# Cross attention on one core: where the pairs of score maxima of the next head stand in each block of four key tiles

### What does this kernel compute?

```python
q = (query @ Wq.T).reshape(B, Tq, N_HEADS, HEAD_DIM).transpose(0, 2, 1, 3)
k = (context @ Wk.T).reshape(B, Tkv, N_KV_HEADS, HEAD_DIM).transpose(0, 2, 1, 3)
v = (context @ Wv.T).reshape(B, Tkv, N_KV_HEADS, HEAD_DIM).transpose(0, 2, 1, 3)
k = jnp.repeat(k, groups, axis=1)
v = jnp.repeat(v, groups, axis=1)
scores = jnp.einsum('bhqd,bhkd->bhqk', q, k) / scale
attn = jax.nn.softmax(scores, axis=-1)
out = jnp.einsum('bhqk,bhkd->bhqd', attn, v)
```

### What was edited?

The plans of the blocks 1 to 6 are new. Each of them now has two pairs, both at place 8, that is after the last scores and ahead of the first weighted sum; blocks 1, 3 and 5 have four singles where they had six. The blocks 2, 4 and 6 had their second pair at place 10, between the second and the third weighted sum. The second of the two pairs goes to S[0], the banks that held the scores of tiles T and T+2: it waits for the exponential of tile T+2 in place of a reduction in MX, and the next block's first scores wait for its reduction. On VectorE the two reductions stand behind each other, ahead of the sum of tile T+3. Block 0 (one pair each at places 9 and 11) and block 7 keep their plans.

```diff
-PLANS = (((3, 4), (9, 11)), ((1, 2, 3, 4, 5, 6), (8,)), ((1, 2, 3, 4, 5, 6), (8, 10)), ((1, 2, 3, 4, 5, 6), (8,)),
-         ((1, 2, 3, 4, 5, 6), (8, 10)), ((1, 2, 3, 4, 5, 6), (8,)), ((1, 2, 3, 4, 5, 6), (8, 10)), ((1, 2, 3, 4), ()))
+PLANS = (((3, 4), (9, 11)), ((1, 2, 4, 5), (8, 8)), ((1, 2, 3, 4, 5, 6), (8, 8)), ((1, 2, 4, 5), (8, 8)),
+         ((1, 2, 3, 4, 5, 6), (8, 8)), ((1, 2, 4, 5), (8, 8)), ((1, 2, 3, 4, 5, 6), (8, 8)), ((1, 2, 3, 4), ()))

+def in_scores(b):
+    two = tiles_at(b)[1]
+    return two[1][1] if len(two) == 2 and two[0][0] == two[1][0] else None

-            def reduce_pair(g, i):
+            def reduce_pair(g, i, scores=False):
                 dve.wait_ge(mx_filled, reduced(g) + i + 2)
                 c, u = divmod(i, QT)
-                src = (MX, ACC)[i // 2 % 2] if g == 0 else MX
+                src = S[0] if scores else (MX, ACC)[i // 2 % 2] if g == 0 else MX
                 nc.vector.tensor_reduce(mpart[:, c, u:u + 2], src[:], AX.X, ALU.max).then_inc(mx_reduced, 2)

                     for _, i in two[:1]:
                         reduce_pair(g + 1, i)
+                    if g + 1 < KV and in_scores(b) is not None:
+                        reduce_pair(g + 1, in_scores(b), True)
...
                     for _, i in two[1:]:
-                        reduce_pair(g + 1, i)
+                        if i != in_scores(b):
+                            reduce_pair(g + 1, i)

-                pe.wait_ge(mx_reduced, reduced(g) + max(i + n - 2, 0))
+                if n:
+                    pe.wait_ge(mx_reduced, reduced(g) + max(i + n - 2, 0))

-            def fill_pair(g, i):
+            def fill_pair(g, i, scores=None):
                 c, u = divmod(i, QT)
                 if g == 0:
                     if i >= 4:
                         pe.wait_ge(mx_reduced, i - 2)
+                elif scores is not None:
+                    fill_waits(g, i, 0)
+                    pe.wait_ge(probs_ready, scores + 1)
                 else:
                     fill_waits(g, i, 2)
-                dst = (MX, ACC)[i // 2 % 2] if g == 0 else MX
+                dst = S[0] if scores is not None else (MX, ACC)[i // 2 % 2] if g == 0 else MX

                     if T >= 2:
                         pe.wait_ge(probs_ready, T - 1)
+                    if g + 1 < KV and t % 4 == 0 and t and in_scores(t // 4 - 1) is not None:
+                        pe.wait_ge(mx_reduced, reduced(g + 1) + in_scores(t // 4 - 1) + 2)

                     for p, i in two:
                         if p == here:
-                            fill_pair(g + 1, i)
+                            fill_pair(g + 1, i, g * KT + 4 * b + 2 if i == in_scores(b) else None)
```

### What does the profiler show before the change?

How to read it: one execution, slowest core, us unless ns; L and a number is a source line. 1 busy time by engine, 2 the same in 40 slices (tenths; PEclk the granted TensorE clock), 3 DMA queues, 4 the chain that set the end, 5 groups by cost and what they waited for, 6 DMA issues and landing times.

```text
span 530.2 us, 7141 instructions
## 1 busy us (share of the span) xinstructions
PE 502.0 (95%) x2547; PEld 327.8 (62%) x2547; DVE 356.1 (67%) x577; ACT 290.8 (55%) x493; POOL 321.7 (61%) x211
## 2 busy tenths in 40 slices
PE   5999989999999999999999999999998777899997
PEld 4778765655655546555555455656476443689996
DVE  3388894886766888857978842533444999326886
ACT  2867734443557745467856454445536886143552
POOL 2423535777778998978999969575769200002551
PEclk9999999999999999999999999999999577999999
DMA  6222002000000000000000442000092000015300
GB/s 218 80 79 80 1 1 91 1 0 2 0 2 0 1 1 0 1 0 2 1 1 1 159 192 126 0 0 2 20 362 95 0 2 1 1 40 173 90 22 21
DMA packets 16251, 24.79 MB, mean 47 GB/s; under 512 B 1622, under 2 KB 12504, under 8 KB 15832
## 3 DMA queue, kind: packets, MB, share of 16 engines
q1 hardware_dynamic: 16216, 24.34, 13.6%
HBM read 24.01 MB, written 0.33 MB: 46 GB/s over the span
## 4 chain that ended last, share of the span: by engine, by line
PE 84%; DVE 6%; ACT 3%; DMA 3%; issue 1%; SPq 1%; POOL 0%; DVEq 0%; ACTq 0%
PE ACC L1147 22%; PE S L1136 13%; PE S L1137 11%; PE MX L1041 6%; PE ACC L1344 5%; PE S L1311 5%; PE S L1078 4%; PE MX L1055 4%; PE S L1090 4%; DMA sw_sb<-sw_dram 2%; PE S L1011 2%; PE MX L1267 2%; DVE mpart L765 1%; SPq L373 1%; ACT ex L653 1%
## 5 line engine op out<-in xcount | busy, mean ns | idle before, releaser
L437 POOL TENSOR_TENSOR sum_p<-sum_p,probs 128x512 f32<-128x512 f32 (+1 forms) x123 | 220.0, 1789 | 47.9 <-ACT probs L579 34.1
L579 ACT ACTIVATE probs<-S 128x1024 f32<-128x1024 f32 x128 | 129.7, 1026 | 124.2 <-PE S L1137 118.8
L1147 PE MATMUL ACC<-probs,V 128*64 128x512 f32 x512 | 120.2, 601 | 0.0
L771 DVE TENSOR_REDUCE mpart<-MX 128x1 f32<-128x512 f32 x126 | 86.8, 691 | 31.0 <-PE MX L1041 30.2
L1136 PE MATMUL S<-Q,K 128*128 128x512 f32 x256 | 106.6, 416 | 0.5 <-ACT probs L579 0.4
L1137 PE MATMUL S<-Q,K 65*128 65x512 f32 x256 | 101.2, 395 | 0.0
L765 DVE TENSOR_REDUCE mpart<-MX 128x2 f32<-128x1024 f32 x49 | 59.9, 1222 | 19.1 <-PE MX L1055 16.9
L1136 PEld LDWEIGHTS S<-Q,K 128*128 128x128 f32 x256 | 48.5, 189 | 38.5 <-issue 25.1
L1147 PEld LDWEIGHTS ACC<-probs,V 128*64 128x64 f32 x512 | 32.6, 136 | 58.6 <-issue 51.8
L817 DVE TENSOR_TENSOR ACC<-ACC,probs 128x512 f32<-128x512 f32 x65 | 45.0, 693 | 31.4 <-ACT probs L579 31.2
L1137 PEld LDWEIGHTS S<-Q,K 65*128 65x128 f32 x256 | 48.4, 189 | 9.1
(11 more groups left out here) (205 smaller groups left out, 875.4 us busy)
## 6 DMA issues: line engine op xcount, KB each, us to landing
w_sb<-w_dram SPq DMA_DIRECT2D x2, 4096.0 KB, 13.9
raw<-ctxT_dram SPq DMA_DIRECT2D x8, 512.0 KB, 3.6
spread<-cw_scratch SPq DMA_DIRECT2D x32, 128.0 KB, 3.0
sw_sb<-sw_dram SPq DMA_DIRECT2D x2, 1024.0 KB, 15.0
wq_sb<-wq_dram SPq DMA_DIRECT2D x1, 1024.0 KB, 5.5
wo_sb<-wo_dram SPq DMA_DIRECT2D x1, 1024.0 KB, 5.2
awk_sb<-awk_dram SPq DMA_DIRECT2D x2, 512.0 KB, 5.2
awq_sb<-awq_dram SPq DMA_DIRECT2D x1, 512.0 KB, 3.9
```

The costliest lines, as they stand in the source:

```text
L437: nc.gpsimd.tensor_tensor(total[:, cols], total[:, cols], probs[:, T % RING, cols], op=ALU.add).then_inc(psum_added, 1)
L579: nc.scalar.activation(probs[:, T % RING], S[T % 2].rearrange("p u q -> p (u q)"), ACT.Exp, scale=XSCALE).then_inc(probs_ready, 1)
L771: nc.vector.tensor_reduce(mpart[:, c, u:u + 1], MX[:, i % 2, :], AX.X, ALU.max).then_inc(mx_reduced, 1)
L1147: last = mm(ACC[HD * b:HD * b + HD, 0, :], V[:, t, g * HD:g * HD + HD], probs[:, T % RING, b * 512:b * 512 + 512], start=(t == 0), stop=(t ...
```

### How long did it take before?

| | |
|---|---|
| time, median of 3 runs | 532.39 us |
| the profiled execution: its own time | 532.05 us |
| the profiled execution: its span | 530.2 us |
| PE busy | 502.0 us (95%) |
| DVE busy | 356.1 us (67%) |
| ACT busy | 290.8 us (55%) |
| POOL busy | 321.7 us (61%) |
| share of the chain of waits: PE | 84% |
| share of the chain of waits: DVE | 6% |
| rough scores, singles: L1041, x126 | 50.1 us, 398 ns of one |
| rough scores, pairs: L1055, x98 | 24.6 us, 496 ns of one |
| reductions of singles: DVE L771, x126 | 86.8 us, 691 ns of one |
| reductions of pairs: DVE L765, x49 | 59.9 us, 1222 ns of one |

### What was expected?

TensorE was taken to bound the stretch where the change acts. Gains of 9 x 0.36 + 9 x 0.14 = 4.5 us, less 0.3 us for GpSimd and VectorE, gave 528.2 us, range 526.9 to 530.6 us.

### What happened to the run time?

The kernel now needs 0.88% less time.

The changed kernel takes 528.27 us (median of 4 runs, 526.80 to 529.72), the kernel before beside it 532.38 us. The ratio is 0.9912 with a 95% interval of 0.9896 to 0.9929, that is 3.8 to 5.5 us less. The profiled execution took 526.80 us, its span is 525.0 us (before: 532.05 and 530.2).

The account below looks back on a forecast made before the run.

Parts of the forecast that it names:

- that pair's price: Blocks 2, 4 and 6: a pair amid the weighted sums costs 0.60 us, block 2's 9.93 us against block 3's 9.33 us.
- a pair behind another pair: Second of two pairs back to back: costs 0.24 us where nothing holds it, saving 0.36 us in blocks 2, 4, 6.
- no wait: Blocks 2, 4 and 6: the second pair hardly waits for the exponential of tile T+2, expected to end near the first pair's start.
- the estimated wait of 0.1 us: Blocks 1, 3 and 5: the second pair comes a single earlier and loses 0.1 us, leaving 0.14 us gained per block.
- the term that was mis-sized: Block 1, counted like blocks 3 and 5: two singles go, one pair comes, 0.1 us lost, 0.14 us gained.
- What was taken off for GpSimd and VectorE: 0.3 us off the whole gain: GpSimd, with 9.32 us of work for blocks of 9.2 to 9.6 us, and VectorE may slow them.
- the sum of 4.5 us: Blocks 1 to 6 of three heads: 9 x 0.36 + 9 x 0.14 us gained, before the 0.3 us taken off.

### Why was the prediction right, and which terms were off?

It forecast 528.2 us and a gain; 528.27 us was measured, 4.1 us less than before.

**The main cause: changes of matmul shape.** The prediction took the difference between a block with a pair amid its weighted sums (9.93 us) and one without (9.33 us) as that pair's price, 0.60 us, and a pair behind another pair as one matmul step, 0.24 us, so that moving it would save 0.36 us. That was right: blocks 2, 4 and 6 went from 9.92 to 9.58 us, 0.34 us each, and with these blocks changed alone the kernel took 529.78 us against 533.41 us. (The 0.24 us came from 5.34 us over 22 matmuls and so holds the two longer steps at the ends of that run; the plain step is 0.23 us.) The prediction did not say why the pair was dear. TensorE leaves the matmul shape of the weighted sums (128 rows x 64 columns of the array) for that of the pair (64 rows x 128 columns) and comes back to it, and each change costs it about 0.18 us. With both pairs one weighted sum later, which adds one change and nothing else, these blocks took 9.73 us; with the second pair at its old place but free of its wait for VectorE they took 9.93 us, and the kernel as long as before (ratio 0.9998, 0.9977 to 1.0019). A run of 16 sums takes 3.58 us and one of 8 takes 1.87 us, so cutting the run in two costs 0.16 us. A pair by itself takes 0.43 us where it adds 0.23 us behind another pair, which is 0.20 us more. Together they make the 0.35 us. The steps between starts show where it lies: from the last scores to the first pair 0.32 us (257.52 to 257.84), from the first scores of a block to the next matmul 0.34 us (262.08 to 262.42), where neighbours of one shape stand 0.23 us apart. So do scores that use 128 and 65 rows in turn: that difference of shape is free. The Trainium skill, in "TensorEngine Tiling (Array Packing)", section "Key Properties", says that a change of tiling mode drains the TensorE. The traces agree with it in that each change costs time, 0.15 to 0.20 us.

**The second pair needs banks of its own.** The prediction counted on no wait where the second pair comes behind the exponential of tile T+2. In block 2 that exponential ends near 257.8 us, the first pair starts at 257.84 us and the second at 258.17 us, one pair's step behind it. Without S[0], both pairs in MX, the second came 1.89 us behind the first and the kernel, changed so in blocks 2, 4 and 6 alone, took 544.92 us against 533.41 us. So the move would have lost 11.5 us there without the bank.

**Blocks 3 and 5: the estimated wait of 0.1 us came in two of six.** The prediction gave these blocks 0.14 us each: two singles fewer, one pair more, and 0.1 us lost because the second pair comes early for the exponential of tile T+2. In four of the six they took 9.13 us, 0.20 us less than before, and the second pair started 0.34 us behind the first, much as in block 2. Block 5 of the second and third head took 9.21 and 9.26 us, so the mean gain is 0.17 us. The timeline of TensorE after, block 5 of the third head:

```profile
285.72 0.50 PE L1071 MATMUL MX<-K,Q 64*128 64x512 f32 x2
286.06 0.50 PE L1071 MATMUL S<-K,Q 64*128 64x512 f32 x2
286.49 3.65 PE L1165 MATMUL ACC<-probs,V 128*64 128x512 f32 x16
```

The step from the second pair to the sums is 0.43 us, where block 3 has 0.35 us (267.28 to 267.63). The load of the second pair's weights starts there 0.11 us behind the end of the exponential, in block 3 0.05 us behind it. In the kernel this pair is the first on a new chunk of keys, and `fill_waits` has it wait for their conversion too (`late_keys`) in the two later heads. The second pair of block 4 has the same extra wait, but there the exponential is over before the first pair starts, and nothing is lost. So about 0.1 us went to the second pair's waits in these two blocks. This is read from the traces; no run took the extra wait away.

**Block 1: the term that was mis-sized.** It was counted with blocks 3 and 5, at 0.14 us, and gained 0.25, 0.50 and 0.48 us in the three heads, 1.2 us together where 0.4 us had been summed up. The cause in the third head is in the trace before (the second head has the same step of about 0.4 us at the same single), in the timeline of all engines and of PEld:

```profile
247.27 1.61 DVE L845 TENSOR_TENSOR K<-kraw,K 64x512 fp32r<-64x512 f32 x1
...
248.81 1.28 DVE L771 TENSOR_REDUCE mpart<-MX 128x1 f32<-128x512 f32 x2
...
249.54 0.50 PE L1041 MATMUL MX<-K,Q 128*128 128x512 f32 x1
```

```profile
249.54 0.19 PEld L1041 LDWEIGHTS MX<-K,Q 128*128 128x128 f32 x1 [0.43 <-DVE mpart L771]
```

VectorE is held up by a conversion of keys, so the third single, at place 3, waited for the first one's reduction. It started 0.40 us behind its neighbour in place of 0.23 us, and the step after it took 0.33 us, so the wait cost about 0.27 us, which with the 0.20 us that block 3 gained makes nearly the 0.48 us. In the new plan nothing stands at place 3, and by place 4 the bank is free. With the blocks 1, 3 and 5 changed alone, block 1 went from 9.62 to 9.14 us here too. With this term the gain in the attention was 5.42 us, where 4.5 us had been summed up.

**What was taken off for GpSimd and VectorE.** 0.3 us were taken off because GpSimd had 9.32 us of work in a block of 9.93 us. Blocks 2 and 4 of the second and third head took 9.57 to 9.60 us and block 3 9.13 us, as in the first head where GpSimd has less to do, so it gave back nothing that these blocks show. In block 5 of the two later heads about 0.1 us was lost, but at the second pair, as said above.

**What came back later.** The chain of waits, first before and then after, has the same two pieces of self attention, both free of the change:

```profile
427.63 2.36 PE MX L1267 x16
...
455.93 2.01 PE S L1286 x8
```

```profile
421.79 2.70 PE MX L1285 x16
...
450.72 2.01 PE S L1304 x8
```

The first lies 5.84 us earlier than before and the second 5.21 us: 0.6 us went back between them. Of the 5.84 us, 5.42 us are the gain in the stretch and 0.40 us lay ahead of it (it starts at 91.32 us after and 91.72 us before), where the plans are the same: over the traces of all seven kernels this start lies between 91.32 and 92.22 us, in no order that follows the change. The granted clock from the first to the second had a mean of 0.85 before and 0.83 after (full speed and half of it by turns), so the work met a little more of the half clock. The stretch is 28.30 us long before and 28.93 us after, and length times mean clock is 24.1 and 24.0 us, nearly the same. That the clock made the 0.6 us is read from the two traces; no run tried it. The median gain of 4.1 us is also less than the 5.25 us between the two profiled executions; the runs after lie between 526.80 us and 529.72 us, the slowest with a mean granted clock of 0.964 where the profiled one had 0.973. The interval of the gain, 3.8 to 5.5 us, holds the 5.42 us of the stretch, so four runs can't say that the rest of the shortfall is more than spread. The close match of forecast and median thus owes something to luck: the blocks gained 0.9 us more than the sum of 4.5 us, and the median is 1.3 us short of what they gained.

### What carries over to other kernels?

Where TensorE is the bound, count how often its matmul shape changes along the program (here between 128x128, two halves of 64x128, and 128x64; 65 rows in place of 128 did not count), and put matmuls of one shape next to each other, here 0.18 us for each change saved, as long as each has a free bank to write: a bank whose last reader has just ended is as good as a new one. A releaser that the profile names for idle weight loads isn't a cost until the matmuls themselves stand idle or a kernel without the wait is faster. Before pricing a repeated block as one, compare its first instance with the others: a neighbour's work can hold it up.

### What did the runs show that was not expected?

A wait costs TensorE more than its length: the single that started 0.17 us late in block 1 was followed by a step of 0.33 us where 0.23 us is usual, the same 0.10 us that follow a change of shape (262.08 to 262.42 us after). With both pairs in MX, the pair that had waited 1.39 us took 0.43 us to the next start, where one that follows another without a wait takes 0.33 us. And the busy time of TensorE, 213.70 of 213.75 us before and 208.33 of 208.33 us after, showed neither the changes of shape nor their loss; only the steps from start to start did.
